# A gated feed-forward kernel: the down products of a body in one run, and another order of SyncE's stores and gathers

## The chip, the core and the metric

The kernel runs on one core of a Trainium2 chip. The metric is the device time of the launch in microseconds; lower is better. A profile of one execution shows when each instruction of each engine ran.

## The reference

The input x has 16 batches of 256 tokens with 256 features. A condition vector of each batch scales the features, after a root-mean-square normalisation of each token. Then:

```
scale = cond @ norm_w.T + 1
h  = x * scale * rsqrt(mean(x*x) + 1e-6)
val, gate = split(h @ up_w.T)                  # 1024 columns each
h  = val * gelu(gate)
hq = round(h * 127 / rowmax|h|) * rowmax|h| / 127      # 8-bit values per token
wq = clip(round(down_w / mean|down_w|), -1, 1) * mean|down_w|
y  = hq @ wq.T + x
```

## The kernel before, in words

**Tiles.** 128 tokens are a tile, and four tiles (two batches) are a body; there are 8 bodies, 0 to 7, of tiles 0 to 3. Bodies 0 and 1 are written out, bodies 2 to 6 are a loop on each engine, body 7 is written out again.

**TensorE.** A tile has four quarters of six f32 matmuls with 512 columns: gate and val of the left half of the 1024 columns, then gate and val of the right half (`gate_half` and `val_half`, both record line 440). The weights and activations are split into a high and a low part, which is why a quarter has 2 × 3 matmuls. Between the third and the fourth quarter of tile j stands the down product (`down_product`, line 466: eight bf16 matmuls of 256 columns) of tile j − 1 of the body before, or at j = 0 of tile 3 two bodies before. It waits for the gather of that tile (`turned`), and for an older result (`y_done`) that frees its PSUM bank; products alternate between two banks, `y_ps[0]` and `y_ps[1]`.

**VectorE and ScalarE.** For each half of a tile ScalarE forms gelu (line 563), and VectorE multiplies it by val and takes the maximum of each row (`h_half`, lines 746 to 755). `row_factors` (lines 784 to 789) makes the quantising factor. ScalarE rounds the tile of 1024 columns to bf16 integers (`rounded`, lines 572 and 582). VectorE transposes it in 32 × 32 squares (`turn_blocks`, line 803) into one of two slots of `h_blocks`, one tile later. After each down product VectorE adds the scaled product to x (`result`, line 815) and makes the factor of a later result (`row_results`, line 794). In tiles 0 and 2 it also scales inputs ahead (`scaled_parts`, lines 693 and 698).

**SyncE.** The transposed squares still have to change places across partitions. SyncE stores a slot to DRAM (`store_blocks`, line 275, one DMA) and, once that has landed, gathers it back in another order into `h_q` (`gather_blocks`, line 283, four DMAs of 64 KB in rows of 128 bytes). A gather waits until the down product that last read its part of `h_q` is done (`y_ready`), and for the store. SyncE also loads x for two bodies later (`load_rows`, `load_columns`, after the store of tile 1) and stores finished rows of y (`store_row`). All of it is one queue in program order: an instruction that waits holds what is behind it. In each tile the order is store j, a row or the loads, gather j.

**The end.** In body 7 the last two tiles are transposed by TensorE (`near_transposes`, line 480, and line 534) and not by stores and gathers. After its last quarter TensorE makes the products of tile 3 of body 6 and of tiles 0 and 1 of body 7, and then those of the transposed tiles.

Of the kernel before, what the change touches and what calls it, by code (L numbers as in the profile page):

```python
# [15 lines left out]
P = 128  # L16
# [23 lines left out]
def gated_ffn(nc, x_rows, x_cols, cond_norm_t, up_t, down_t, out_rows):  # L40
# [12 lines left out]
    with ExitStack() as ctx:  # L53
# [51 lines left out]
        dequant = sb("dequant", [P, TILES + 1], F32)  # L105
# [78 lines left out]
        blocks_stored = sem("blocks_stored")  # L184
# [54 lines left out]
        def two_before(i, j):  # L239
# [3 lines left out]
        ends_y = {(last_body, 0): y_ps[0], (last_body, 1): spare_ps, (last_body, 2): val_ps[0],  # L243
                  (last_body, TILES - 1): val_ps[1]}

        def y_of(i, j):
            return ends_y[i, j] if isinstance(i, int) and (i, j) in ends_y else y_ps[j % 2]

        @block.sync
        def _(sp):  # L250
# [18 lines left out]
            def store_blocks(i, j, reused):  # L269
                t = i * TILES + j  # L270

                wait_alone(sp, h_blocks_ready, t + 1, sp_passed)
                if reused:
                    wait_alone(sp, turned[j], 16 * QUADS * i, sp_passed)
                sp.dma_start(block_rows[j], h_blocks[:, j % 2, :]).then_inc(blocks_stored, 16)

            def gather_blocks(t, j, reused):

                if reused:
                    wait_alone(sp, y_ready, t - TILES + 1, sp_passed)  # L280
                wait_alone(sp, blocks_stored, 16 * (t + 1), sp_passed)
# [34 lines left out]
            body(0, True, True, False, False)  # L316
            body(1, False, True, False, False)
            with sp.Fori(2, bodies - 2) as i:
                body(i, False, True, False)
            body(bodies - 2, False, False, False)  # L320
            body(bodies - 1, False, False, True)
# [57 lines left out]
        def _(pe):  # L379
# [80 lines left out]
            def down_product(i, j, reused):  # L460
                pe.wait_ge(turned[j], 16 * QUADS * (i + 1))
                if reused:
                    pe.wait_ge(y_done, i * TILES + j - 1)
# [19 lines left out]
            def body(i, last, second=False):  # L483
                for j in range(TILES):
# [8 lines left out]
                    if last and j == TILES - 1:  # L493
                        down_product(*before(i - 1, j), True)
                        near_transposes()
                    elif second and j >= 1:
                        if j == 1:
                            pe.wait_ge(down_q_ready, 1)
                            pe.wait_ge(h_ready, HALVES * TILES)
                        down_product(i - 1, j - 1, j == TILES - 1)  # L500
                    elif not second:
                        down_product(*before(i - 1, j), True)
# [17 lines left out]
            with pe.Fori(2, last_body) as i:  # L520
                body(i, False)
            body(last_body, True)
            down_product(last_body - 1, TILES - 1, True)
            down_product(last_body, 0, True)
            down_product(last_body, 1, False)
# [155 lines left out]
        def _(dve):  # L681
# [110 lines left out]
            def row_results(j, column):  # L792

                nc.vector.tensor_scalar(dequant[:, column:column + 1], rowmax[:, j:j + 1], down_factor[:, :],
                                        None, ALU.mult).then_inc(dequant_ready, 1)

            def turn_blocks(i, j, reused):
# [3 lines left out]
                if reused:  # L801
                    dve.wait_ge(blocks_stored, 16 * (t - 1))
# [4 lines left out]
            def result(i, j):  # L807
# [5 lines left out]
                dve.wait_ge(dequant_ready, t + 1)  # L813
                column = TILES if isinstance(i, int) and (i, j) == (last_body, TILES - 1) else j
                nc.vector.scalar_tensor_tensor(row, y_of(i, j)[:, 0:D], dequant[:, column:column + 1], row,
# [8 lines left out]
            def first_body():  # L824
# [19 lines left out]
                for j in range(TILES):  # L844
                    row_results(j, j)

            def second_body():
# [11 lines left out]
                dve.wait_ge(y_done, 1)  # L859
                row_results(0, 0)  # L860
# [7 lines left out]
                dve.wait_ge(y_done, 2)  # L868
                row_results(1, 1)
# [5 lines left out]
                dve.wait_ge(y_done, 3)  # L875
                row_results(2, 2)

            def body(i, last):
                for j in range(TILES):
                    early_turn = last and j in (1, 2)  # L880
                    h_half(i, j, 0)
                    if j == 0:
# [3 lines left out]
                    if early_turn:  # L886
                        turn_blocks(*before(i, j), True)
                    if last and j == TILES - 1:

                        result(i - 1, j - 1)  # L890
# [7 lines left out]
                    if last and j == TILES - 1:  # L898
# [6 lines left out]
                        dve.wait_ge(y_done, i * TILES + j - TILES)  # L905
                        row_results(j - 1, j - 1)
                    else:
                        if not early_turn:
                            turn_blocks(*before(i, j), True)
                        result(*before(i - 1, j))  # L910
                        dve.wait_ge(y_done, i * TILES + j - TILES)
                        row_results((j - 1) % TILES, (j - 1) % TILES)
# [25 lines left out]
            with dve.Fori(2, bodies - 1) as i:  # L938
# [4 lines left out]
            row_results(TILES - 1, TILES)  # L943
# [39 lines left out]
```

## Time and profile before

| | |
|---|---|
| median of three runs | 219.33 us (217.98 to 219.7) |
| profiled execution | 217.69 us |
| its span, first to last instruction | 215.9 us |
| granted TensorE clock | 1.000 |
| TensorE matmul busy | 210.8 us, 98% |
| VectorE busy | 185.3 us, 86% |
| ScalarE busy | 143.2 us, 66% |
| GpSimd busy | 23.9 us, 11% |
| chain that ended last | TensorE 84%, DMA 6%, VectorE 4%, SyncE's queue 3% |

The profiled execution is one run, some 1.6 us shorter than the median. Its span is 1.8 us less than its time. "PE" is TensorE's matmuls, "PEld" its weight loads, "DVE" VectorE, "ACT" ScalarE, "POOL" GpSimd, "SPq" SyncE's queue of DMA issues. The chain that ended last is followed back from the last instruction, at each step to what released it.

### The profile page before, as it was taken

The numbers are of one execution on the slowest core, as the hardware profiler recorded it, in microseconds if no ns is written. First come the engines' busy times: TensorE is split into PE (matmuls) and PEld (weight loads), VectorE is DVE, ScalarE is ACT, GpSimd is POOL, SyncE is SP. The second block draws the span as 40 slices with busy tenths as digits, with TensorE's granted clock in tenths as the row PEclk, the third lists the DMA queues.
The fourth block names the chain that finished last, engine by engine and source line by source line (L and its number), as shares of the span: only waits on it lengthen the run. The fifth ranks groups of instructions, "written<-read, shape, count | busy, mean of one in ns | idle before, by whom it ended". The sixth has DMA issues, their size and how long they took to land.

```text
span 215.9 us, 4247 instructions
## 1 busy us (share of the span) xinstructions
PE 210.8 (98%) x1061; PEld 169.9 (79%) x1061; DVE 185.3 (86%) x413; ACT 143.2 (66%) x205; POOL 23.9 (11%) x121
## 2 busy tenths in 40 slices
PE   5999999999999999999999999999999999999994
PEld 3788888888788888878888878888887888888784
DVE  1879889999899988989788997889789897997874
ACT  3475899998757967568557785469764685676421
POOL 1000321002300050002300032000500013000000
DMA  6992003853488455945594549525583453445444
GB/s 166 381 351 87 2 3 85 262 116 85 93 206 229 102 146 137 299 98 144 116 319 101 139 94 253 143 67 142 137 269 69 92 139 80 129 95 146 101 100 146
DMA packets 74828, 31.67 MB, mean 147 GB/s; under 512 B 64512, under 2 KB 65344, under 8 KB 74688
## 3 DMA queue, kind: packets, MB, share of 16 engines
q1 hardware_dynamic: 74592, 31.21, 53.5%
q10 hardware_dynamic: 224, 0.33, 0.7%
q8 instruction: 4, 0.07, 0.1%
q14 instruction: 8, 0.07, 0.1%
HBM read 19.47 MB, written 12.06 MB: 146 GB/s over the span
## 4 chain that ended last, share of the span: by engine, by line
PE 84%; DMA 6%; DVE 4%; SPq 3%; issue 2%; DVEq 0%
PE val_ps L440 29%; PE gate_ps L440 29%; PE y_ps L466 9%; DMA block_rows<-h_blocks 4%; PE gate_ps L396 3%; SPq L283 3%; PE y_ps L396 3%; PE val_ps L396 3%; DMA cond_norm_sb<-cond_norm_t 1%; PE spare_ps L440 1%; PE setup_ps L396 1%; PE spare_ps L396 1%; PE setup_ps L440 1%; DMA h_q<-block_rows 1%; DVE h L746 1%
## 5 line engine op out<-in xcount | busy, mean ns | idle before, releaser
L563 ACT ACTIVATE gelu<-gate_ps,rs 128x512 f32<-128x512 f32 x58 | 39.0, 674 | 48.2 <-PE gate_ps L440 43.1
L746 DVE TENSOR_TENSOR h<-val_ps,gelu 128x512 f32<-128x512 f32 x57 | 39.2, 689 | 11.6 <-PE val_ps L440 8.6
L440 PE MATMUL val_ps<-up_hi,xs_hi 128*128 128x512 f32 (+1 forms) x108 | 44.1, 408 | 0.0
L440 PE MATMUL val_ps<-up_hi,xs_lo 128*128 128x512 f32 (+1 forms) x108 | 42.1, 390 | 0.0
L440 PE MATMUL val_ps<-up_lo,xs_hi 128*128 128x512 f32 (+1 forms) x108 | 42.0, 389 | 0.0
L440 PE MATMUL gate_ps<-up_hi,xs_hi 128*128 128x512 f32 x108 | 42.0, 389 | 0.0
L440 PE MATMUL gate_ps<-up_lo,xs_hi 128*128 128x512 f32 x108 | 42.0, 389 | 0.0
L440 PE MATMUL gate_ps<-up_hi,xs_lo 128*128 128x512 f32 x108 | 42.0, 389 | 0.0
L582 ACT ACTIVATE h_int<-h_round 128x1024 bf16<-128x1024 f32 x30 | 40.9, 1364 | 0.9
L572 ACT ACTIVATE h_round<-h,round_bias,quant 128x1024 f32<-128x1024 f32 x28 | 34.9, 1245 | 6.6 <-DVE quant L789 6.4
L803 DVE STREAM_TRANSPOSE h_blocks<-h_int 128x512 int32<-128x512 int32 x30 | 33.4, 1112 | 1.0 <-ACT h_int L582 0.6
L466 PE MATMUL y_ps<-down_q,h_q 128*128 128x256 bf16 x232 | 30.2, 274 | 0.0
L466 PEld LDWEIGHTS y_ps<-down_q,h_q 128*128 128x128 bf16 x232 | 20.5, 98 | 9.1 <-issue 7.1
L440 PEld LDWEIGHTS gate_ps<-up_hi,xs_hi 128*128 128x128 f32 x108 | 20.3, 188 | 4.4
L440 PEld LDWEIGHTS val_ps<-up_hi,xs_lo 128*128 128x128 f32 x108 | 20.3, 188 | 4.3
L440 PEld LDWEIGHTS gate_ps<-up_hi,xs_lo 128*128 128x128 f32 x108 | 20.3, 188 | 4.3
L440 PEld LDWEIGHTS gate_ps<-up_lo,xs_hi 128*128 128x128 f32 x108 | 20.3, 188 | 4.3
L440 PEld LDWEIGHTS val_ps<-up_hi,xs_hi 128*128 128x128 f32 x108 | 20.3, 188 | 3.5
L440 PEld LDWEIGHTS val_ps<-up_lo,xs_hi 128*128 128x128 f32 x108 | 20.4, 189 | 3.3
L751 DVE TENSOR_REDUCE h<-h 128x1 f32<-128x512 f32 x30 | 20.6, 686 | 1.0
L755 DVE TENSOR_REDUCE absmax<-h 128x1 f32<-128x513 f32 x29 | 19.9, 688 | 1.0
L337 POOL TENSOR_SCALAR ms<-sumsq 128x4 f32<-128x4 f32 x7 | 1.4, 193 | 124.4 <-ACT square L554 124.4
(131 smaller groups left out, 234.4 us busy)
## 6 DMA issues: line engine op xcount, KB each, us to landing
block_rows<-h_blocks SPq DMA_DIRECT2D x30, 256.0 KB, 2.3
h_q<-block_rows SPq DMA_DIRECT2D x120, 64.0 KB, 2.7
x_sb<-x_rows SPq DMA_DIRECT2D x8, 512.0 KB, 3.9
y_rows<-x_sb SPq DMA_DIRECT2D x15, 256.0 KB, 2.3
xt_sb<-x_cols SPq DMA_DIRECT2D x7, 512.0 KB, 5.0
up_sb<-up_t SPq DMA_DIRECT2D x3, 512.0 KB, 7.9
down_sb<-down_t SPq DMA_DIRECT2D x1, 1024.0 KB, 5.9
xt_sb<-x_cols SPq DMA_DIRECT2D x2, 128.0 KB, 2.6
```

What stands on the lines that cost most here:

```text
L283: sp.dma_start(h_q[:, j, :].rearrange("p (g q x) -> p q g x", g=QUADS, q=QUADS)[:, q, :, :], block_rows[j, q * SQUARE:(q + 1) * SQUARE].re ...
L337: nc.gpsimd.tensor_scalar(v, sumsq[:, tiles], 1.0 / D, EPS, ALU.mult, ALU.add).then_inc(ms_ready, 1)
L396: mm = nc.tensor.matmul(out[:, :], x_parts[:, j // per_batch, k, tokens], up_part[:, n, k, :], start=start, stop=stop)
L440: mm = nc.tensor.matmul(out[:, 0:columns.stop - columns.start], x_part, up_part[:, n, k, columns], start=(m == 0), stop=(m == len(every) - 1))
L466: mm = nc.tensor.matmul(y_of(i, j)[:, 0:D], rows[:, n // QUADS, n % QUADS, :], down_q[:, n, :], start=(n == 0), stop=(n == FCH - 1))
L563: nc.scalar.activation(gelu[:, gelu_slot(i, j, c), :], pair(i, j, c)[0][:, :], ACT.Gelu, scale=rs[:, j:j + 1]).then_inc(gelu_ready, 1)
L572: nc.scalar.activation(h_round[:, slot, :], h_of(i, j)[:, 0:FF], ACT.Identity, scale=quant[:, j:j + 1], bias=bias[:, :])\
L582: nc.scalar.activation(h_int[:, slot, :].rearrange("p (f e) -> p e f", e=HALVES), h_round[:, slot, :].rearrange("p (e f) -> p e f", e=HALV ...
L746: nc.vector.tensor_tensor(rows[:, columns], pair(i, j, c)[1][:, :], gelu[:, gelu_slot(i, j, c), :], ALU.mult)\
L751: nc.vector.tensor_reduce(rows[:, FF:FF + 1], rows[:, columns], AX.X, ALU.max, apply_absolute_value=True).then_inc(absmax_ready, 1)
L755: nc.vector.tensor_reduce(absmax[:, :], rows[:, BLOCK:FF + 1], AX.X, ALU.max, apply_absolute_value=True).then_inc(absmax_ready, 1)
L803: nc.vector.transpose(h_blocks[:, slot, :].bitcast(I32).rearrange("p (r g c) -> p g r c", r=QUADS, g=QUADS), h_int[:, slot, :].bitcast(I32 ...
```

## The change

All four down products of body i − 1 are made in one run of 32 matmuls, before the last quarter of tile 2 of body i. They go to four PSUM banks. Body 1 keeps single products for body 0; body 2 makes the last of these in its tile 0 and is therefore written out too, so that the loops of TensorE and VectorE begin at body 3. In body 7 the run has three products; the fourth, of tile 3 of body 6, stays behind the last quarter. VectorE makes the four factors of a body in one instruction of four columns at the body's start, and the results in two pairs, after tile 2 and between the halves of tile 3. SyncE's order within a body is another one, and the stores of the two slots signal two semaphores.

The core of the diff:

```diff
-        ends_y = {(last_body, 0): y_ps[0], (last_body, 1): spare_ps, ...}
+        RUN_TILE = 2
+        run_y = [y_ps[0], y_ps[1], setup_ps, spare_ps]
+        ends_y = [y_ps[0], y_ps[1], val_ps[0], val_ps[1]]
...
 # SyncE
-            def body(i, first, load, last, late_row=True):
-                for j in range(TILES):
-                    by_tensor = last and j >= TILES - 2
-                    if not by_tensor:
-                        store_blocks(i, j, not first)
-                    if j == 0 and late_row:
-                        store_row((i - 1) * ROWS - 1)
-                    if j == per_batch and not first:
-                        store_row((i - 1) * ROWS)
-                    if load and j == 1:
-                        load_rows(i + 2)
-                        load_columns(i + 2)
-                    if not by_tensor:
-                        gather_blocks(i * TILES + j, j, not first)
+            def first_body():
+                store_blocks(0, 0, False)
+                gather_blocks(0, 0, False)
+                store_blocks(0, 1, False)
+                load_rows(2)
+                load_columns(2)
+                gather_blocks(0, 1, False)
+                store_blocks(0, 2, False)
+                store_blocks(0, 3, False)
+                gather_blocks(0, 2, False)
+                gather_blocks(0, 3, False)
+
+            def body(i, load, last, late_row=True):
+                store_blocks(i, 0, True)
+                if late_row:
+                    store_row((i - 1) * ROWS - 1)
+                store_blocks(i, 1, True)
+                gather_blocks(i, 0, True)
+                if not last:
+                    store_blocks(i, 2, True)
+                    if load:
+                        load_rows(i + 2)
+                        load_columns(i + 2)
+                gather_blocks(i, 1, True)
+                if not last:
+                    gather_blocks(i, 2, True)
+                    store_blocks(i, 3, True)
+                store_row((i - 1) * ROWS)
+                if not last:
+                    gather_blocks(i, 3, True)
...
 # TensorE
+                pe.wait_ge(y_done, last_body * TILES - 1)     # in last_val_half
...
-                    elif not second:
-                        down_product(*before(i - 1, j), True)
+                    elif third and j == 0:
+                        down_product(i - 2, TILES - 1, 2)
+                    elif not second and j == RUN_TILE:
+                        for n in range(TILES - 1 if last else TILES):
+                            down_product(i - 1, n, (i - 1) * TILES if n == 0 else None)
...
 # VectorE
-            def row_results(j, column):
-                nc.vector.tensor_scalar(dequant[:, column:column + 1], rowmax[:, j:j + 1], ...
+            def row_results(factors):
+                nc.vector.tensor_scalar(factors[:, :], rowmax[:, :], ...
...
             def body(i, last, third=False):
                 for j in range(TILES):
                     h_half(i, j, 0)
                     if j == 0:
+                        row_results(dequant)
                         scaled_parts(i, 1, True)
+                    if j == TILES - 1:
+                        result(i - 1, 2)
+                        if not last:
+                            result(i - 1, 3)
...
-                        result(*before(i - 1, j))
-                        dve.wait_ge(y_done, i * TILES + j - TILES)
-                        row_results((j - 1) % TILES, (j - 1) % TILES)
+                        if third and j == 0:
+                            result(i - 2, TILES - 1)
+                        if j == RUN_TILE:
+                            result(i - 1, 0)
+                            result(i - 1, 1)
```

## Rows read from the trace of the kernel before

**Rows 1.** Busy us (count) of PE, PEld, DVE, ACT, POOL, clock; one loop period.

```profile
137.39:162.83 25.44, 25.44 (x130) 20.53 (x128) 22.23 (x49) 16.73 (x24) 3.14 (x16) 1.00 0.55 144
```

**Rows 2.** The chain that ended last, two tiles of the loop: start, length, what.

```profile
128.91 0.89 PE y_ps L466 x8
131.19 1.36 PE gate_ps L440 x6
135.27 0.89 PE y_ps L466 x8
```

**Rows 3.** TensorE in order of time, last tile and tail: start, length, instruction.

```profile
200.99 0.39 PE L440 MATMUL gate_ps<-up_hi,xs_hi 128*128 128x512 f32 x1
206.37 0.36 PE L440 MATMUL val_ps<-up_hi,xs_hi 128*128 128x256 f32 x1
207.89 1.92 PE L466 MATMUL y_ps<-down_q,h_q 128*128 128x256 bf16 x16
209.95 1.05 PE L466 MATMUL spare_ps<-down_q,h_q 128*128 128x256 bf16 x8
210.83 0.61 PE L534 MATMUL gate_ps<-ident,h_round 128*128 128x128 f16 x8
```

**Rows 4.** VectorE in order of time, body 5, and the last tile's first h.

```profile
147.68 0.69 DVE L746 TENSOR_TENSOR h<-val_ps,gelu 128x512 f32<-128x512 f32 x1
149.01 0.61 DVE L693 TENSOR_SCALAR xs_hi<-xt_sb,scale_sb 128x256 fp32r x2
150.32 0.69 DVE L746 TENSOR_TENSOR h<-val_ps,gelu 128x512 f32<-128x512 f32 x1
152.32 1.11 DVE L803 STREAM_TRANSPOSE h_blocks<-h_int 128x512 int32<-128x512 int32 x1
153.35 0.45 DVE L815 SCALAR_TENSOR_TENSOR x_sb<-y_ps,dequant,x_sb 128x256 f32 x1
153.83 0.21 DVE L794 TENSOR_SCALAR dequant<-rowmax,down_factor 128x1 f32<-128x1 f32 x1
...
201.19 0.69 DVE L746 TENSOR_TENSOR h<-val_ps,gelu 128x512 f32<-128x512 f32 x1 [0.49 <-PE val_ps L440]
```

**Rows 5.** SyncE's DMA issues in order of time, bodies 3 and 5.

```profile
102.49 2.55 SPq L283 DMA_DIRECT2D h_q<-block_rows  x4
105.30 0.40 SPq L275 DMA_DIRECT2D block_rows<-h_blocks  x1
...
153.61 0.33 SPq L275 DMA_DIRECT2D block_rows<-h_blocks  x1
154.28 0.41 SPq L254 DMA_DIRECT2D x_sb<-x_rows  x1
154.91 0.36 SPq L260 DMA_DIRECT2D xt_sb<-x_cols  x1
```

**Rows 6.** The chain that ended last, bodies 6 and 7: issues and landings.

```profile
191.77 2.00 DMA block_rows<-h_blocks
193.85 0.52 SPq L283
...
195.76 0.63 SPq L283
...
201.85 3.10 DMA block_rows<-h_blocks
...
207.19 2.72 DMA h_q<-block_rows
```

**Rows 7.** Page, part 6, DMA issues: count, KB each, median us to landing.

```profile
block_rows<-h_blocks SPq DMA_DIRECT2D x30, 256.0 KB, 2.3
h_q<-block_rows SPq DMA_DIRECT2D x120, 64.0 KB, 2.7
```

**Rows 8.** VectorE in order of time, body 1, transposition of its tile 2.

```profile
58.34 1.16 DVE L803 STREAM_TRANSPOSE h_blocks<-h_int 128x512 int32<-128x512 int32 x1
```

**Rows 9.** TensorE in order of time, first gate product of body 2's tile 1.

```profile
61.07 0.39 PE L440 MATMUL gate_ps<-up_hi,xs_hi 128*128 128x512 f32 x1
```

More of the change, by code:

```diff
@@ L104, in gated_ffn @@
         quant = sb("quant", [P, TILES], F32)
[L105 removed]
+        dequant = sb("dequant", [P, TILES], F32)
+        end_dequant = sb("end_dequant", [P, TILES], F32)
         down_sum = sb("down_sum", [P, 1], F32)
@@ L183, in gated_ffn @@
         h_blocks_ready = sem("h_blocks_ready")
-        blocks_stored = sem("blocks_stored")
+        blocks_stored = [sem(f"blocks_stored{n}") for n in range(2)]
         near_turned = sem("near_turned")
@@ L315, in _ @@
             load_columns(1)
-            body(0, True, True, False, False)
-            body(1, False, True, False, False)
+            first_body()
+            body(1, True, False, False)
             with sp.Fori(2, bodies - 2) as i:
-                body(i, False, True, False)
-            body(bodies - 2, False, False, False)
-            body(bodies - 1, False, False, True)
+                body(i, True, False)
+            body(bodies - 2, False, False)
+            body(bodies - 1, False, True)
             store_row(batches - ROWS - 1)
@@ L456, in last_val_half, with down_product @@
                 pe.wait_ge(h_ready, HALVES * (bodies * TILES - 1))
+                pe.wait_ge(y_done, last_body * TILES - 1)
                 for out, part in zip(last_val_ps, LAST_PARTS):
                     up_product(out, TILES - 1, 2 * c + 1, part, last_val_ready)
-            def down_product(i, j, reused):
+            def down_product(i, j, results):
                 pe.wait_ge(turned[j], 16 * QUADS * (i + 1))
-                if reused:
-                    pe.wait_ge(y_done, i * TILES + j - 1)
+                if results is not None:
+                    pe.wait_ge(y_done, results)
                 rows = h_q[:, j, :].rearrange("p (g t e) -> p e g t", g=QUADS, e=HALVES)
@@ L481, in near_transposes, with body @@
                 mm.then_inc(near_turned, 1)
-            def body(i, last, second=False):
+            def body(i, last, second=False, third=False):
                 for j in range(TILES):
@@ L519, in _ @@
             body(1, False, True)
-            with pe.Fori(2, last_body) as i:
+            body(2, False, False, True)
+            with pe.Fori(3, last_body) as i:
                 body(i, False)
             body(last_body, True)
-            down_product(last_body - 1, TILES - 1, True)
-            down_product(last_body, 0, True)
-            down_product(last_body, 1, False)
+            down_product(last_body - 1, TILES - 1, None)
+            down_product(last_body, 0, None)
+            down_product(last_body, 1, None)
             low = low_half((TILES - 1) % 2)
@@ L801, in turn_blocks @@
                 if reused:
-                    dve.wait_ge(blocks_stored, 16 * (t - 1))
+                    dve.wait_ge(blocks_stored[slot], 16 * (i * (TILES // 2) + j // 2))
                 nc.vector.transpose(h_blocks[:, slot, :].bitcast(I32).rearrange("p (r g c) -> p g r c", r=QUADS, g=QUADS),
@@ L812, in result @@
                 dve.wait_ge(y_ready, t + 1)
-                dve.wait_ge(dequant_ready, t + 1)
-                column = TILES if isinstance(i, int) and (i, j) == (last_body, TILES - 1) else j
-                nc.vector.scalar_tensor_tensor(row, y_of(i, j)[:, 0:D], dequant[:, column:column + 1], row,
+                dve.wait_ge(dequant_ready, i + 1)
+                factors = end_dequant if static(i) in (0, last_body) else dequant
+                nc.vector.scalar_tensor_tensor(row, y_of(i, j)[:, 0:D], factors[:, j:j + 1], row,
                                                ALU.mult, ALU.add).then_inc(y_done, 1)
@@ L843, in first_body @@
                                         ALU.min, ALU.max).then_inc(down_clip_ready, 1)
-                for j in range(TILES):
-                    row_results(j, j)
+                row_results(end_dequant)
             def second_body():
@@ L874, in second_body, with body @@
                 result(0, 2)
-                dve.wait_ge(y_done, 3)
-                row_results(2, 2)
-            def body(i, last):
+            def body(i, last, third=False):
                 for j in range(TILES):
@@ L881, in body @@
                     h_half(i, j, 0)
+                    if early_turn:
+                        turn_blocks(*before(i, j), True)
                     if j == 0:
+                        row_results(dequant)
                         scaled_parts(i, 1, True)
+                    if j == TILES - 1:
+                        result(i - 1, 2)
+                        if not last:
+                            result(i - 1, 3)
                     if j == per_batch and not last:
                         scaled_parts(i + 1, 0, True)
-                    if early_turn:
-                        turn_blocks(*before(i, j), True)
                     if last and j == TILES - 1:
-                        result(i - 1, j - 1)
                         dve.wait_ge(near_turned, 1)
@@ L937, in _ @@
             second_body()
-            with dve.Fori(2, bodies - 1) as i:
+            body(2, False, True)
+            with dve.Fori(3, bodies - 1) as i:
                 body(i, False)
```

27 lines of the change are left out of this document (10 added, 17 removed).

## The prediction

> **What bounds the kernel now.** I read the busy time by stretch first, then TensorE in order of time, then the queue of SyncE, because the change moves work on all three. In one loop period of 25.44 us TensorE is busy for all 25.44, VectorE for 22.23 and ScalarE for 16.73, with a granted clock of 1.00 [rows 1]: no other engine makes TensorE wait. From one down product to the next is 6.36 us, and a quarter of up products (six matmuls) is 1.36 [rows 2]. So a tile is 4 × 1.36 = 5.44 us of up products and 0.92 of down product. In the tail, where products follow each other, eight matmuls take 210.83 − 209.95 = 0.88 [rows 3]. The only TensorE time that a longer run can save is thus the switch, 0.04 us each.
>
> The rest of the reading is about slack. Today a tile's down product comes a whole body after its up products, so SyncE's store and gather are never late in the loop. After the change all four products of a body stand at one place, tile 2 of the next body, and tile 3 of the body has lost most of its distance. The question is whether its gather lands in time.
>
> **The change, part by part.**
>
> *Switches.* Today 27 products have up products or transposes right behind them: 3 in body 1, 4 in each of bodies 2 to 7. After, such places are 3 in body 1, 2 in body 2 and one in each of bodies 3 to 7, 10 in all. 17 × 0.04 = −0.7 us, all on TensorE, which is the path. Bounds: −0.2 and −1.0, since starts are read to 0.01 and the 0.92 mixes both sides of the switch.
>
> *VectorE.* Three of four factor instructions a body go, and results come in pairs. It has 3.2 us of idle time per period [rows 1], so this costs nothing as long as it isn't more than some 1.5 us late (rival 3).
>
> *The gather of tile 3.* I set t = 0 where TensorE starts the gate products of tile 3 of a body, right after the run and val quarter of tile 2. The run leaves VectorE time to catch up, so it starts the last half of tile 2 with no lag, at 201.19 − 200.99 = 0.20 [rows 3, 4]. From this h to the transposition of the tile before is 152.32 − 150.32 = 2.00, from there to a result 1.03, and each result takes 0.48 [rows 4]. Two results now follow, so h of tile 3 starts at 0.20 + 2.00 + 1.03 + 0.96 = 4.19. Its first half takes 149.01 − 147.68 = 1.33; two more results, 0.96; so the second half starts at 6.48 (its val products are done at about 5.64). Tile 2's transposition starts at 8.48 and ends at 9.59 (1.11 long).
>
> SyncE's new order from there is: store 2, load rows, load columns, gather 1, gather 2, store 3, a row's store, gather 3. It issues in order, and a gather is four DMAs. Prices: transposition end to store 153.61 − (152.32 + 1.11) = 0.18 [rows 4, 5]; store to rows 0.67; rows to columns 0.63; columns to the gather behind it 0.65 (the 0.36 of the issue, and 0.26 to 0.30 for two waits, by the next line); gather to the next DMA 105.30 − 102.49 = 2.81 [rows 5]. Store 3 is issued at 9.6 + 0.18 + 0.67 + 0.63 + 0.65 + 2.81 + 2.81 = 17.3. It isn't VectorE that holds it: tile 3's transposition is done near 15.5 (9.4 + 0.2 for the loop, two h halves of 1.33 and 2.00 with 1.33 of scaling and one factor between, 1.11). The store lands after 2.3 [rows 7], and gather 3 goes out at 19.7; its fourth piece 195.76 − 193.85 = 1.91 later [rows 6], landing 2.7 after that [rows 7], at 24.3. The row's store before gather 3 is issued while the other store is in flight and costs nothing.
>
> TensorE wants tile 3 three tiles, three quarters and three products after t = 0: 3 × 5.44 + 4.08 + 3 × 0.88 = 23.0. So the run waits 24.3 − 23.0 = **1.3 us** before its last eight matmuls. The wait comes back in each body, because everything after it starts from the same t = 0. Two of its terms are the loads' issues (1.3 us): in the old order they stood ahead of one gather, now ahead of all three, with the issue of two whole gathers (5.6 us) between them and store 3.
>
> Bounds on the wait: with store landings of 2.00 and 3.10 [rows 6] in place of 2.3, 0.3 less on VectorE, and 0.3 more in waits that two gathers in a row may need, it lies between 0.7 and 2.4. I take 1.3, which uses the medians.
>
> Which runs: those of bodies 2 to 5, four of them, 4 × 1.3 = +5.2. Body 6 loads nothing, and its tile 3 is multiplied at the end. Body 1's run (in body 2) is fed by the old arrangement of VectorE: its tile 2 is transposed by 58.34 + 1.16 = 59.5 [rows 8], less some 0.2 for two factor instructions that go; the same 24.4 − 9.6 = 14.8 of chain puts gather 3 at 74.1. TensorE, which has tile 1 of body 2 at 61.07 [rows 9], wants it at 61.07 + 5.44 + 4.08 + 2.64 = 73.2: +0.8, bounds 0.2 and 1.9.
>
> *A rule on issue time.* Rows 5 show that SyncE needs 2.55 us to issue one gather, as long as the 2.7 that a piece of it takes to land [rows 7]; that is why I count each issue. The Trainium skill, DMA: Bandwidth & Descriptors, section "Issuing engines are not separate DMA queues", calls the time on the sequencer to start a DMA usually small beside the DMA itself. By that rule the two gathers and loads ahead of store 3 would take next to nothing, no run would wait, and the sum would be −0.5; here the rows speak against it.
>
> *First bodies on SyncE.* In body 0 gather 2 now comes behind store 3, 1.5 us after its own store; that gather waits for its store's landing anyway, over 2 us. Nothing.
>
> *The tail.* In the last tile TensorE has no product between gate products and transposes, and a new wait for result 2 of body 6. VectorE has two results after tile 2's factors: h at 0.20, results at 2.17 and 2.65, h of tile 3 at 3.13, result 2 at 4.45, done at 4.93; TensorE starts its last val products at 206.37 − 200.99 = 5.38 today [rows 3], so without the product of 0.9 at 4.48. +0.5. Against that, today the products at 207.89 end at 207.89 + 16 × 0.11 = 209.65 and the next starts at 209.95, held by the landing of a gather issued at 207.19 [rows 3, 6]; with store 1 ahead of gather 0 in the last body, that gather goes out over 2 us earlier: −0.3. Bounds 0 and +0.8; I take +0.2.
>
> *Sum.* −0.7 + 5.2 + 0.8 + 0.2 = **+5.5 us**, bounds +2.0 (−1.0 + 2.8 + 0.2) and +12 (−0.2 + 9.6 + 1.9 + 0.8). The profiled execution took 217.69 us, its span 215.9 and 1.8 around it: 223.2. The runs shown have a median of 219.33, 1.6 above that execution, so the same sum gives **224.8**.
>
> **The rivals.**
>
> 1. *No gather is late* (not slower). It decides at the wait: if SyncE's chain from transposition to landing is 1.3 us shorter than 14.8, the run is a true run of 32 and the sum is −0.7 + 0.2 = −0.5: 218.8. For it: two waits that I price from one place; the loads' own issue may overlap what I have in series. Against: every link is an issue or landing seen in rows 5 to 7, and SyncE takes them one by one. The rule quoted above says the same as this rival. A half-way case, waits of 0.2 to 0.6, gives +0.3 to +2.2. 0.2 for the two together, most of it the half-way case.
>
> 2. *The queue backs up further.* Two loads, a store and two gathers go out within 8 us: if landings rise from 2.7 to 4 or more, as behind loads they may, the wait is 3 us: −0.7 + 12 + 2.5 + 0.2 = +14, 233. For it: store landings reach 3.10 [rows 6]. Against: the last gather is issued 8 us after the loads. 0.05.
>
> 3. *VectorE becomes the bound.* In the three tiles without products TensorE makes a tile in 5.44 us. VectorE is furthest behind at tile 1's first h, near 15.4 + 0.7 = 16.1 after t = 0; TensorE wants its slot at 3 × 5.44 + 1.36 = 17.7. It decides 1.6 us from here. If it were passed by 0.5, five bodies lose 2.5 more, and the gathers' wait shrinks by as much in part: about 226. 0.04.
>
> **How the numbers follow.** Forecast 0.71, rival 1 with its half-way case 0.20, rival 2 0.05, rival 3 0.04. A change under 1% (2.2 us) can't be told from none. The forecast lies above that nearly always (its low end, +2.0, doesn't): 0.68 of 0.71; with rivals 2 and 3, slower 0.77. Within 1%: rival 1 and the rest of the forecast, less a little, 0.19. Faster 0.04: the switches alone can't give 2.2 us, only something unseen could. Range: 220.0 leaves out rival 1 without wait (0.08) and little of the forecast; 228.5 leaves out rival 2 and the upper end of the bounds.
>
> **What would show it.** In the changed profile: a wait of TensorE's weight load at the down products, put down to the gather's DMA, four times near 1.3 us and once near 0.8, always after 24 of 32 matmuls; a body of about 26.6 us in place of 25.44; store 3 issued right behind gather 2 with the transposition long done. The forecast is wrong if TensorE stays gapless in the loop (rival 1), or waits for val's readers instead (rival 3); its size is wrong if store 3 goes out at another time than 17.3 after tile 3's gate products.

## The result, and the profile after

The changed kernel takes 226.02 us in the median of four executions (225.09 to 226.28), the kernel before 218.79 in the same comparison (217.98 to 219.7). The ratio is 1.033, 95% interval [1.029, 1.037]: slower, by 7.2 us. The forecast was 224.8 (220.0 to 228.5). Here and below, ratios leave disturbed executions out, while medians and ranges hold them all. The profiled execution took 226.14 us with a span of 224.3, against 217.69 and 215.9 before: +8.45.

First the busy time by stretch, columns as in [rows 1]: one loop period, from tile 3's first gate product of body 3 to that of body 4, and a stretch near the end.

```profile
103.47:129.90 26.43, 25.47 (x129) 20.91 (x128) 21.14 (x45) 16.86 (x24) 2.71 (x15) 1.00 0.53 139
168.00:194.00 26.00, 23.91 (x116) 19.41 (x115) 18.44 (x39) 14.38 (x22) 3.15 (x16) 0.93 0.51 129
```

The period of [rows 1] has grown from 25.44 to 26.43, and TensorE is idle for about 1 us of it. VectorE has less to do than before (21.14 for 22.23), so it isn't the new bound. The second stretch shows a granted clock of 0.93, which the kernel before had nowhere in its loop.

The chain of waits says who ends last now, as shares of the span. TensorE had 84% of it before.

```profile
SPq 25%; DVE 23%; PE 19%; DMA 18%; issue 11%; ACT 1%; DVEq 1%; ACTq 0%
```

The wait table (engine, operation and line, releaser: us in all, times, longest) names the place, and TensorE in order of time shows it in body 3's run:

```profile
PEld spare_ps L488 <- DMA h_q<-block_rows: 8.1, 5, 2.4
PE spare_ps L488 <- DMA h_q<-block_rows: 6.7, 5, 2.1
```

```profile
123.88 1.92 PE L488 MATMUL y_ps<-down_q,h_q 128*128 128x256 bf16 x16
125.64 1.04 PE L488 MATMUL setup_ps<-down_q,h_q 128*128 128x256 bf16 x8
127.63 1.05 PE L488 MATMUL spare_ps<-down_q,h_q 128*128 128x256 bf16 x8 [0.96 <-DMA h_q<-block_rows]
```

Twenty-four of the 32 matmuls run without a gap; the last eight, of tile 3, wait for the gather. Starts in the run are 0.11 apart, so the third group leaves TensorE free at 125.64 + 8 × 0.109 = 126.51 and the wait is 1.12 us. Counted in this way the five waits, in the runs of bodies 1 to 5, are 1.18, 1.82, 1.12, 1.13 and 2.25: 7.5 us.

SyncE's queue shows why the gather is late (start, length of the issues, line, count):

```profile
112.89 0.33 SPq L280 DMA_DIRECT2D block_rows<-h_blocks  x1
113.55 0.42 SPq L259 DMA_DIRECT2D x_sb<-x_rows  x1
114.18 0.36 SPq L265 DMA_DIRECT2D xt_sb<-x_cols  x1
114.81 5.56 SPq L288 DMA_DIRECT2D h_q<-block_rows  x8
120.63 0.40 SPq L280 DMA_DIRECT2D block_rows<-h_blocks  x1
121.35 0.36 SPq L271 DMA_DIRECT2D y_rows<-x_sb  x1
122.99 2.54 SPq L288 DMA_DIRECT2D h_q<-block_rows  x4
```

Store 2, the two loads of x, gathers 1 and 2 and store 3 go out one behind the other. Store 3 is issued at 120.63, but what it stores was ready 2.0 us earlier: VectorE's transposition of tile 3 began at 117.50 and took 1.11.

```profile
117.50 1.11 DVE L828 STREAM_TRANSPOSE h_blocks<-h_int 128x512 int32<-128x512 int32 x1
```

The end of the largest wait, in body 5's run (TensorE, order of time):

```profile
178.52 1.04 PE L488 MATMUL setup_ps<-down_q,h_q 128*128 128x256 bf16 x8
181.65 1.05 PE L488 MATMUL spare_ps<-down_q,h_q 128*128 128x256 bf16 x8 [2.09 <-DMA h_q<-block_rows]
...
183.38 0.63 PE L461 MATMUL val_ps<-up_hi,xs_hi 128*128 128x512 f32 x1
183.80 0.63 PE L461 MATMUL val_ps<-up_lo,xs_hi 128*128 128x512 f32 x1
...
187.33 0.39 PE L461 MATMUL val_ps<-up_hi,xs_lo 128*128 128x512 f32 x1
```

After it, from about 183.0 to 186.4, up products start 0.43 apart where 0.23 is usual: the granted clock was at its half level there, 1.2 GHz, for about 1.6 us of loss. The other four waits have no such stretch behind them.

The account of the profiled execution: waits +7.5, clock +1.6, the tail +0.4, the saved switches −0.65 (five bodies at −0.13), and 0.3 less before body 1's tile 3. Sum 8.55 of 8.45. The three other executions had a granted clock of 1.00 and took 225.09 to 226.28 all the same, so this split of the loss is that of one execution; without a trace of the others it isn't known how long their waits were.

### The profile page after: what moved, and what is told of

Read it like the earlier page. It is cut to its first block, busy times and chain, and to the rows that moved or that the text cites. A ratio compares the mean times of both kernels' runs of the same rounds, so it can differ in the third digit from the quotient of the medians.

```text
span 224.3 us, 4136 instructions
## 1 busy us (share of the span) xinstructions
PE 212.2 (95%) x1061; PEld 172.5 (77%) x1061; DVE 177.7 (79%) x389; ACT 143.5 (64%) x205; POOL 24.0 (11%) x121
## 4 chain that ended last, share of the span: by engine, by line
SPq 25%; DVE 23%; PE 19%; DMA 18%; issue 11%; ACT 1%; DVEq 1%; ACTq 0%
SPq L288 21%; DMA block_rows<-h_blocks 9%; DMA h_q<-block_rows 8%; DVE h L771 6%; PE val_ps L461 5%; DVE absmax L780 5%; DVE h_blocks L828 4%; DVE x_sb L840 3%; PE gate_ps L417 3%; PE val_ps L417 2%; PE spare_ps L488 2%; DMA up_sb<-up_t 2%; PE gate_ps L461 2%; DVE rowmax L809 2%; PE setup_ps L417 1%
## 5 line engine op out<-in xcount | busy, mean ns | idle before, releaser
L771 DVE TENSOR_TENSOR h<-val_ps,gelu 128x512 f32<-128x512 f32 x57 | 38.6, 677 | 28.4 <-PE val_ps L461 23.0
L461 PE MATMUL val_ps<-up_hi,xs_hi 128*128 128x512 f32 (+1 forms) x108 | 42.9, 398 | 0.2 <-DVE x_sb L840 0.2
L461 PE MATMUL gate_ps<-up_hi,xs_hi 128*128 128x512 f32 x108 | 42.5, 394 | 0.0
L488 PE MATMUL y_ps<-down_q,h_q 128*128 128x256 bf16 x144 | 17.8, 273 | 0.1
L488 PEld LDWEIGHTS y_ps<-down_q,h_q 128*128 128x128 bf16 x144 | 13.2, 98 | 4.3 <-issue 2.6
```

The lines of the kernel that those rows point to most:

```text
L461: mm = nc.tensor.matmul(out[:, 0:columns.stop - columns.start], x_part, up_part[:, n, k, columns], start=(m == 0), stop=(m == len(every) - 1))
L771: nc.vector.tensor_tensor(rows[:, columns], pair(i, j, c)[1][:, :], gelu[:, gelu_slot(i, j, c), :], ALU.mult)\
```

## The experiments

The theory under test: all that the change costs is tile 3's gather, held by what stands ahead of it in SyncE's one queue. Its rivals: the megabyte that the loads move is what delays it, not SyncE's time (rival D in the expectations); VectorE is late (rival V); or the run of 32 costs something by itself. In the profiled execution of each kernel, us after the first gate product of tile 3 (as t = 0 in the prediction), and waits in the five runs; each ratio is to the kernel before on the same chip:

| kernel | store 3 out, bodies 2 to 5 | waits, bodies 1 to 5 | sum | median, us | ratio to before [95%] |
|---|---|---|---|---|---|
| after | 17.1 to 17.7 | 1.18 1.82 1.12 1.13 2.25 | 7.5 | 226.02 | 1.033 [1.029, 1.037] |
| e1 | 15.1 to 15.3 | 4.62 0 0 0 0 | 4.6 | 224.41 | 1.027 [1.022, 1.033] |
| e2 | 16.9 to 17.5 | 0.97 1.72 0.62 1.29 1.41 | 6.0 | 223.80 | 1.026 [1.021, 1.031] |
| e3 | 15.2 to 15.5 | 0.98 0 0.97 0 0.59 | 2.5 | 220.55 | 1.010 [1.006, 1.015] |
| e4 | 15.8 to 16.5 | 0.80 1.24 0.31 0 0.09 | 2.4 | 219.22 | 1.004 [1.001, 1.008] |
| e5 | 15.2 to 15.3 | 0.61 0 0 0.16 0 | 0.8 | 219.30 | 1.005 [1.001, 1.008] |
| e6 | (old products) | none | 0 | 217.73 | 0.997 [0.993, 1.001] |
| e7 | 19.2 to 19.8 | 2.28 3.80 3.64 3.06 2.90 | 15.7 | 238.62 | 1.092 [1.087, 1.097] |
| e8 | 15.2 to 15.3 | 2.02 0 0 0 0 | 2.0 | 219.83 | 1.008 [1.004, 1.013] |
| e9 | 16.8 to 17.8 | 0.96 2.25 0.24 1.54 1.41 | 6.4 | 226.19 | 1.043 [1.035, 1.050] |
| e10 | (old products) | none | 0 | 218.14 | 1.000 [0.997, 1.004] |
| e11 | 15.2 to 15.3 | none | 0 | 216.84 | 0.995 [0.992, 0.999] |
| e12 | (old products) | none | 0 | 218.03 | 0.999 [0.996, 1.003] |

Tile 3 is wanted at 23.03 in every kernel with the run. (In body 1, where two single products stand in between, t = 0 is set 23.03 us ahead of that time, 1.8 us behind the first gate product.) The waits are those of the one profiled execution, which need not be a typical one: in e1, e3, e4 and e7 it was the longest of its kernel (226.74, 221.43, 221.48 and 239.89 us), in e5 and e9 the shortest (217.66 and 225.01). The spans are not compared to tenths: in these profiles t = 0 of body 1 lies anywhere from 49.7 to 52.1 us after the span's start. The loads in all of this are those of x (two expectations call them weight loads or the like).

**e6: the new order of SyncE alone**, with the down products in pieces as before. To the kernel before is added:

```diff
+            def body(i, load, last, late_row=True):  # SyncE, as in the changed kernel
+                store_blocks(i, 0, True)
+                ...
+                store_blocks(i, 1, True)
+                gather_blocks(i, 0, True)
+                ...
```

> The kernel before with only SyncE's new order and the two semaphores of the stores; products stay single, a tile apart, as before. Theory: gather 3 lands as late as in the changed kernel, but its product comes a body later, so nothing waits: as the kernel before, within 0.5 us (218.3 to 219.3). Rival (the new order itself slows the stores or the transpositions): 220 or more.

Measured: 0.997 [0.993, 1.001], no gap in TensorE's loop. The same queue is just as long there: in bodies 1 to 5 store 3 goes out 7.5 to 8.0 us behind store 2, and gather 3 lands 24.2 to 26.8 us after tile 3's first gate product. That would be too late for the 23.03 of a run, but here the product starts at 35.9, 9 us or more after the landing. The order costs nothing by itself; it takes the run to make the gather late.

**e1: the old order, with the run of 32.**

```diff
-                store_blocks(i, 1, True)
                 gather_blocks(i, 0, True)
+                store_blocks(i, 1, True)
+                if load:
+                    load_rows(i + 2)
+                    load_columns(i + 2)
+                gather_blocks(i, 1, True)
                 if not last:
                     store_blocks(i, 2, True)
-                    if load: ...
-                gather_blocks(i, 1, True)
```

> The changed kernel with SyncE's old order in a body (store j, a row or the loads, gather j); the run of 32 stays. Theory (SyncE's own queue: issues and landings in series between tile 2's transposition and gather 3): gather 3 no longer stands behind two whole gathers; it goes out one landing after tile 3's transposition (15.1 + 0.2 + 2.3 = 17.6 after tile 3's gate products, landed at 22.2, wanted at 23.0), so no run waits and the time is 218 to 219 us, no wait of TensorE for a gather in bodies 2 to 6. Rival V (the bunched results delay VectorE and with it the transposition): nothing changes, 226. Rival D (the 1 MB of loads is what delays the gathers on the DMA engines): gather 3 is as far behind the loads as before, 224 or more.

Bodies 2 to 5 did as expected: gather 3 landed at 21.8 to 22.3 and no run waited. Body 1 did not, and that I hadn't worked out. SyncE's queue there:

```profile
57.09 2.54 SPq L288 DMA_DIRECT2D h_q<-block_rows  x4
59.82 0.48 SPq L280 DMA_DIRECT2D block_rows<-h_blocks  x1
60.34 0.43 SPq L259 DMA_DIRECT2D x_sb<-x_rows  x1
60.82 0.51 SPq L265 DMA_DIRECT2D xt_sb<-x_cols  x1
62.35 2.55 SPq L288 DMA_DIRECT2D h_q<-block_rows  x4
65.08 2.30 SPq L280 DMA_DIRECT2D block_rows<-h_blocks  x1
...
72.60 0.34 SPq L280 DMA_DIRECT2D block_rows<-h_blocks  x1
74.93 2.55 SPq L288 DMA_DIRECT2D h_q<-block_rows  x4
```

Each gather waits on the queue for the landing of its own store, and nothing is issued meanwhile; store 2's issue took 2.30 us behind the loads instead of 0.33. Gather 3 landed at 27.6 and the run waited 4.62 us. What issuing the next store ahead of a gather avoids is just this. So the median of 224.41 missed the theory's 218 to 219 and met rival D's 224 or more, but not rival D's condition: in bodies 2 to 5, which load the same megabyte, gather 3 was not late. One wait in body 1, and the half clock that went with it, make the loss.

**e2: the loads issued by ScalarE.** It takes their issue off SyncE and leaves their transfer where it was: in body 3 they go out at 113.49 and 114.00, in the changed kernel at 113.55 and 114.18. ScalarE's loop is written out for it.

```diff
                     store_blocks(i, 2, True)
-                    if load:
-                        load_rows(i + 2)
-                        load_columns(i + 2)
...
+                    if j == 0 and not last:          # ScalarE, in tile 0
+                        act_loads(i + 1)
```

> The changed kernel with the loads of rows and columns issued by ScalarE in tile 0 of the next body, about when SyncE issued them, and ScalarE's loop written out; SyncE's order is else as changed. Theory: SyncE's chain loses two issues, 1.3 us, and the waits (1.1 to 2.3 us) fall by that: 0 to 1 us are left, 219 to 221 us. Rival D: the transfers are the same and at nearly the same time, so the waits stay: 225 or more. Rival V: 226.

It came out at 223.80, between the theory's 219 to 221 and the rivals' 225 or more. In body 3:

```profile
113.35 0.33 SPq L281 DMA_DIRECT2D block_rows<-h_blocks  x1
113.93 6.68 SPq L289 DMA_DIRECT2D h_q<-block_rows  x8
120.87 0.40 SPq L281 DMA_DIRECT2D block_rows<-h_blocks  x1
```

Gather 1 goes out 0.58 us after store 2 instead of 1.92, as the theory has it; but the eight pieces now take 6.68 us instead of 5.56, since one of them (at 117.44) is held for 1.82, and store 3 leaves at 16.9, hardly earlier. The first piece of gather 1 landed after 5.31 us, where 2.7 is the median of [rows 7]. So the 1.3 us that the prediction booked as the loads' issue is not SyncE's alone: a queue free of their issue is held up while they are under way. The Trainium skill, DMA: Bandwidth & Descriptors, section "Issuing engines are not separate DMA queues", says that DMAs of several engines run on the same 16 DMA engines and interleave, and that issuing from several saves only the issue time. This trace agrees: 1.3 us of issue saved, 1.1 lost again in the gathers.

**e7: two more DMAs behind the loads**, 128 rows of 8 bytes each.

```diff
                         load_rows(i + 2)
                         load_columns(i + 2)
+                        for n in range(2):
+                            sp.dma_start(spare_rows[...], ones[:, 0:2])
```

> The changed kernel with two small DMAs more on SyncE (128 rows of 8 bytes each, written to a place nobody reads) behind the loads of a body, 10 in all. Theory: each is one more issue of 0.6 us in the chain ahead of gather 3, so each of five waits grows by 1.2 us: +6, 232 us, and more if the longer wait lowers the clock again. Rival D: their 1 KB is nothing to the DMA engines: 226.

It took 238.62 us; 232 was expected, and more if the clock fell. In body 3:

```profile
122.01 0.89 SPq L320 DMA_DIRECT2D spare_rows<-ones  x2
123.15 7.13 SPq L290 DMA_DIRECT2D h_q<-block_rows  x8
130.54 0.40 SPq L282 DMA_DIRECT2D block_rows<-h_blocks  x1
```

Gather 1 goes out 1.1 us later behind the loads than in the changed kernel, which is the two issues; store 3 moved by 1.5 to 2.6, as the pieces of the gathers were held again (7.13 for 5.56). The waits rose by 8.2 us, and after four of the five the clock fell, where it fell after one in the changed kernel.

**e9: two small DMAs in the loads' place**, 16 rows of 8 bytes, the loads ahead of store 1.

```diff
+                if load: ...                         # the two loads
                 store_blocks(i, 1, True)
                 gather_blocks(i, 0, True)
                 if not last:
                     store_blocks(i, 2, True)
                     if load:
-                        load_rows(i + 2)
-                        load_columns(i + 2)
+                        for n in range(2):
+                            sp.dma_start(spare_rows[...], ones[0:16, 0:2])
```

> The changed kernel with its two weight loads issued early (ahead of store 1), and in their old place behind store 2 two small DMAs of 16 rows x 8 bytes, which move next to nothing. It parts the issue of a DMA from its transfer. Theory (what costs is SyncE's issue time in series, 0.6 us a DMA): store 3 goes out at about 16.9 us, waits of 0.7 to 0.9 us remain in most runs, 221 to 222 us. Rival (what costs is the megabyte that the loads move ahead of gather 1): store 3 at 15.7 to 16, waits gone, about 218.5 us.

226.19, as slow as the change itself, and above what either side expected (221 to 222, and 218.5): its waits are 6.4 us, where the theory's 0.7 to 0.9 a run would make 4 or so. Store 3 was as late as the theory says, or later (16.8 to 17.8, where 16.9 was expected; 15.8 to 16.5 in e4, which has its loads out of this place as well), and the rival is out: the megabyte isn't needed there. But it didn't part issue from transfer as cleanly as meant. In body 3:

```profile
114.55 0.34 SPq L282 DMA_DIRECT2D block_rows<-h_blocks  x1
115.07 0.89 SPq L321 DMA_DIRECT2D spare_rows<-ones  x2
116.23 5.44 SPq L290 DMA_DIRECT2D h_q<-block_rows  x8
121.94 0.40 SPq L282 DMA_DIRECT2D block_rows<-h_blocks  x1
```

The second small DMA landed only after 4.65 us, and the pieces of gather 1 behind it after 3.6 to 4.2. With 128 bytes ahead of it in the queue the gather landed about as late as with 512 KB ahead (3.7 to 4.3 in body 3 of the changed kernel). Body 3 is also the mildest case: in bodies 2, 4 and 5, with waits of 1.41 to 2.25, a piece of gather 2 was held in the issue besides, for 1.44 to 1.59 us.

**e4: the loads ahead of store 2; e3: gather 1 ahead of store 2.** Each takes one thing out of the stretch between store 2 and store 3.

```diff
                 gather_blocks(i, 0, True)
+                if load: ...                         # e4
+                gather_blocks(i, 1, True)            # e3
                 if not last:
                     store_blocks(i, 2, True)
-                    if load: ...                     # e4
-                gather_blocks(i, 1, True)            # e3
```

> The changed kernel with the two loads ahead of store 2 instead of behind it; the three gathers stay where they are. Theory: the chain behind tile 2's transposition loses 1.3 us of issue, so the waits of 1.1 to 2.3 us fall to 0 to 1 us: 219 to 221 us. Rival D: the loads start 2.5 us earlier and are done earlier, so the waits fall too, by up to that: 218 to 219. Rival V: 226.

> The changed kernel with one line moved: gather 1 ahead of store 2, in time in which SyncE waits for tile 2's transposition anyway. Theory: store 3 goes out as soon as tile 3 is transposed (15.2 instead of 17.2 after the gate products of tile 3), gather 3 lands at 22.3 against 23.0: no wait, 218 to 219 us. Rival D: the loads now stand behind gather 1 and nearer to gathers 2 and 3, so these are as late or later: 226 or more. Rival V: 226.

Both took away two thirds of the waits (2.4 and 2.5 us left of 7.5). e4 gave 219.22, within the 219 to 221 expected; e3 gave 220.55, where 218 to 219 was expected. In e3 the loads stand directly ahead of gather 2 and store 3, and store 3 pays, in body 3:

```profile
114.08 0.42 SPq L259 DMA_DIRECT2D x_sb<-x_rows  x1
114.72 0.36 SPq L265 DMA_DIRECT2D xt_sb<-x_cols  x1
116.07 2.72 SPq L288 DMA_DIRECT2D h_q<-block_rows  x4
119.05 1.71 SPq L280 DMA_DIRECT2D block_rows<-h_blocks  x1
```

It begins on time, at 15.5, but its issue takes 1.71 us instead of 0.40 and it lands after 3.67.

**e5: e3, and the last val products wait for an earlier result.** The banks of tiles 1 and 2 are exchanged, so that the bank which the last val products take is free after result 1 and not 2.

```diff
-        run_y = [y_ps[0], y_ps[1], setup_ps, spare_ps]
+        run_y = [y_ps[0], setup_ps, y_ps[1], spare_ps]
...
-                pe.wait_ge(y_done, last_body * TILES - 1)
+                pe.wait_ge(y_done, last_body * TILES - 2)
```

> As the run with gather 1 ahead of store 2, and the products of tiles 1 and 2 exchange their PSUM banks, so that the last quarter of body 7 waits for result 1 of body 6 and not for result 2. Theory: the wait of 0.43 us ahead of the last val products goes: 0.3 to 0.5 us less than with gather 1 ahead alone, 217.6 to 218.6 us, which is 0 to 0.5% less than the kernel before. If that wait is only moved on (VectorE's chain at the end is what counts), no difference to the run with gather 1 ahead alone.

The added wait of the tail is gone: the last val products start 0.43 us after the start of the transposes ahead of them, not 0.84. The median is 219.30, over the 217.6 to 218.6 expected, though the profiled execution took 217.66. In bodies 2 to 5 gather 3 lands at 22.4 to 23.2 against the 23.03 wanted, so a little delay turns into a wait; how long the waits of the timed executions were isn't seen.

**e8: both moves and the banks; e10: its order with the old products.**

```diff
                 if late_row: ...
+                if load:
+                    load_rows(i + 2)
+                    load_columns(i + 2)
                 store_blocks(i, 1, True)
                 gather_blocks(i, 0, True)
+                gather_blocks(i, 1, True)
                 if not last:
                     store_blocks(i, 2, True)
-                    if load: ...
-                gather_blocks(i, 1, True)
-                if not last:
                     gather_blocks(i, 2, True)
```

> The run of 32, with the loads and gather 1 issued ahead of store 2, and the PSUM banks of tiles 1 and 2 exchanged so that the last val products wait for an earlier result. Theory (what makes gather 3 late stands in SyncE's queue behind store 2): store 3 goes out about 15.2 us after the gate of tile 3 starts, gather 3 has landed at about 22 where 23.0 is wanted, no wait in any of the five runs, no fall of the clock, and what is left of the change is its 17 saved switches, -0.65 us: 217 to 218.3 us, ratio 0.993 to 0.999. Rival (the run of 32 costs something that is no wait for a gather): 218.7 or more, as the order with gather 1 ahead alone gave, with no gap in front of the matmuls.

> The kernel before with SyncE's order of e8 (loads and gather 1 ahead of store 2), its down products in pieces of 8 as they were. Both theories: no gather is late, the time of the kernel before within 0.5 us (217.5 to 218.8). The difference between e8 and this run is then the price of the run of 32 itself: -0.3 to -0.7 us if only the saved switches are left, above 0 if the run costs something besides the wait.

In bodies 2 to 5 of e8 all went as expected: store 3 at 15.2, gather 3 landed at 21.8 to 22.2, no wait. In body 1 store 1 stood right behind the loads and landed only after 5.96 us; gather 1 waited for it, store 2 went out at 12.2 instead of 9.8, and the run waited 2.02. So the median of 219.83 met the rival's number, but not its condition, which was no gap ahead of the products. e10 took the time of the kernel before, as expected; with that wait left in e8, the two don't give the price of the run by itself.

**e11: body 1 freed as well; e12: its order with the old products.** SyncE issues nothing between 13 and 32 us of the span, so the loads for bodies 2 and 3 go there.

```diff
             load_columns(1)
+            load_rows(2)
+            load_columns(2)
+            load_rows(3)
+            load_columns(3)
             first_body()                             # without its loads
-            body(1, True, False, False)
+            body(1, False, False, False)
```

> e8, and body 1's part of SyncE's queue freed as well: the weights-like loads of x for bodies 2 and 3 are issued before the first body's stores, where SyncE's queue is empty from 13 to 32 us, so that body 1 loads nothing. Theory (all that the run of 32 costs is gather 3 behind SyncE's queue): store 3 at 15.2 us after the gate of tile 3 in all five bodies, gather 3 landed at about 22 against 23.0 wanted, no wait at all, and only the saved switches are left: 0.7 us under e12, 217.0 to 218.0 us, ratio 0.993 to 0.999. Rival (the run costs something besides the waits, which only timed runs show): 218.7 or more, 0.5 us or more above e12, with no gap ahead of the products.

> The kernel before with SyncE's whole order of e11, its down products in pieces of 8. Both theories: no gather late, the time of the kernel before within 0.5 us (217.8 to 218.8). It is what e11 is set against, run by run on the same chip: under the theory e11 is 0.3 to 0.9 us shorter, under the rival 0.5 us or more longer.

e11: 216.84 us, 0.995 [0.992, 0.999]; e12: 218.03, 0.999 [0.996, 1.003]. The loop period of e11, its run of body 3 and SyncE's queue ahead of it:

```profile
100.76:126.06 25.30, 25.30 (x130) 21.00 (x128) 21.13 (x45) 16.86 (x24) 3.05 (x17) 1.00 0.57 152
```

```profile
122.92 1.04 PE L488 MATMUL y_ps<-down_q,h_q 128*128 128x256 bf16 x8
123.79 1.04 PE L488 MATMUL spare_ps<-down_q,h_q 128*128 128x256 bf16 x8
124.58 0.48 PE L461 MATMUL val_ps<-up_hi,xs_hi 128*128 128x512 f32 x1
```

```profile
110.57 0.40 SPq L280 DMA_DIRECT2D block_rows<-h_blocks  x1
112.85 2.54 SPq L288 DMA_DIRECT2D h_q<-block_rows  x4
116.06 0.33 SPq L280 DMA_DIRECT2D block_rows<-h_blocks  x1
...
118.18 2.54 SPq L288 DMA_DIRECT2D h_q<-block_rows  x4
```

No wait is left in any of the five runs. Store 3 goes out 0.17 us after its transposition, gather 3 lands at 21.8 to 22.2, and TensorE is busy for all of a period of 25.30. Between the medians of e11 and e12 lie 1.2 us, between their means 0.97 us (95% interval 0.24 to 1.70, from twelve executions of each), at the upper end of the 0.3 to 0.9 that the switches were to give. This shows the theory: with no late gather, and with the tail's wait gone by the exchanged banks, the run of 32 costs nothing, and a gain of the size of the saved switches appears. e11 is the fastest kernel here, by a margin near what can be measured.

## Why the prediction was right, and where its size was off

- **What bounds.** In the loop TensorE waited for one thing only, the gather of tile 3 in the run, as forecast: slack did decide. VectorE wasn't the bound: tile 3's transposition ended at 15.1 (forecast 15.5), and where the queue is free (e11) store 3 leaves right behind it. Rival 3 falls.
- **Switches.** −0.04 us each was forecast; a period without waits is 25.30 for 25.44 with three switches fewer, 0.047 each. Right.
- **VectorE's steps up to store 2.** h of tile 3 at 3.96 (forecast 4.19), its second half at 6.09 (6.48), tile 2's transposition done at 9.24 (9.59). A little early, because results follow each other closer than the 0.48 of [rows 4].
- **SyncE's chain.** From transposition to store 3: 0.17, 0.66, 0.63, 0.63, 2.89, 2.93 (forecast 0.18, 0.67, 0.63, 0.65, 2.81, 2.81): store 3 at 17.15 in body 3, forecast 17.3. The sum came out; its explanation did only by half. It counted the loads' 1.3 us as SyncE's issue time; by e2 it isn't regained when another engine issues them. The rows on which the issue was counted, 2.55 us for a gather, held in every kernel wherever no piece was held up. By the Trainium skill's rule that was weighed there (DMA: Bandwidth & Descriptors, "Issuing engines are not separate DMA queues": the issue is usually small beside the DMA) the time would have been 218.8, which the measurement excludes; e2 agrees with the rest of that rule.
- **The wait, the term that was mis-sized.** Four at 1.3 and one at 0.8, 6.0 in all, were forecast; 7.5 were measured. The landings made most of the difference in the four. The working took medians of a whole kernel [rows 7], 2.3 for a store and 2.7 for a gather's piece; in this stretch they were 2.3 to 2.65 (mean 2.5) and 2.4 to 3.2 (mean 2.9). Body 5 (2.25 for 1.3; store 3 at 17.66, as a piece ahead of it was held for 1.24) and body 2 (1.82) have nearly all of it. Body 1's 1.18 for 0.8 is no landing: its gather landed at 74.02, forecast 74.1, but TensorE wanted it at 72.89 and not 73.2. That the 74.1 was met is luck: tile 2's transposition ended at 58.50, 0.8 earlier than counted, and the chain behind it took 15.5 and not 14.8, with a piece held for 1.19. Each wait lies inside its bounds, 0.7 to 2.4 and 0.2 to 1.9.
- **The clock, a term that was missing.** +1.6 us in the profiled execution. Nothing in the profile of before shows TensorE after a wait in the loop, but the prediction should have asked what a wait of 2.4, its own upper bound, does to the clock; the sum put it at nothing.
- **The tail.** The new wait ahead of the last val products is +0.41 (0.84 less the 0.43 of e5; forecast +0.5). The wait that was to go (−0.3) stayed in good part, 0.24: gather 0 of the last body waited for its store, which took 4.85 us to land, and gather 1 stood behind it. Together +0.4 for +0.2.
- **The numbers.** +5.5 forecast, +8.45 between the profiled executions, +7.2 between medians. Rival 1 (no gather is late) was not this kernel, but e11 is what it described. Rival 2 had the right direction, but asked for landings of 4 us and more of the last gather; they stayed under 3.3.

What stays open: what holds a piece of a gather in the issue. Loads of 512 KB do it (e2, e3), and so do DMAs of 128 bytes (e9), so it isn't their bytes alone. Now and then an issue is stretched with neither near: 1.05 us for a store at 99.18 in the changed kernel, 1.59 for a piece at 98.05 in e9. Whether it is the number of DMAs in flight or their slow landing, no run tells.

## What to carry to other kernels

Gathering work into one run moves the last input's deadline forward, here by half a body (from 35.9 to 23.0 us after tile 3's first gate product), so the chain of issues and landings that brings it, link by link on its queue, decides; price it with the landings of that very stretch and not with a kernel's median. A load that nobody is waiting for is best issued where the queue is empty (here before the first body), as each DMA ahead of a late store cost 0.6 us here and often as much again (e7). When a change loses by such a wait, free the queue before giving up the change: the same run of 32 went from 1.033 to 0.995 with nothing but another order of SyncE and two exchanged banks.

## What the runs showed of the hardware

- TensorE's clock fell to its half level, 1.2 GHz, behind waits of 2.25 us (after, body 5), 2.25 (e9), 2.28, 3.06, 3.64 and 3.80 (e7), and within the one of 4.62 (e1): 4 to 8 matmuls of 512 columns then start 0.43 us apart or somewhat more, and not 0.23. It did not fall behind waits of 2.02 (e8) and less, nor behind the 2.90 in e7's body 5. In each case TensorE had worked without a gap since the wait before, or through the loop up to the first.
- The issue of one DMA isn't a constant: 0.33 to 0.63 us as a rule, but up to 2.5 for a piece or a store issued some 3 to 6 us behind the loads, even when another engine issued those (1.82 in body 3 of e2, 2.49 in body 2), and up to 1.6 behind the small DMAs of e9.
- A DMA of 16 rows of 8 bytes took 4.65 us to land right behind a first one like it that took 1.72, and the pieces of the gather behind it took 3.6 to 4.2 (e9, body 3).
